# Linear attention on one core: q divided by its sums ahead of its split, y read from its bank, one k block between y's tiles

### Which function is being tuned?

```python
xn = _ln(x, ln_w, ln_b)
q = xn @ Wq + bq
k = xn @ Wk + bk + (1.0 - src_mask) * -1000000.0
q = jax.nn.softmax(q.reshape(b, t, h, dh), axis=-1)
k = jax.nn.softmax(k.reshape(b, t, h, dh), axis=1)
v = ((xn @ Wv + bv) * src_mask).reshape(b, t, h, dh)
att = jnp.einsum('bnhd,bnhl->bhdl', k, v)
y = jnp.einsum('bnhd,bhdl->bnhl', q, att).reshape(b, t, d)
scale, shift = jnp.split((silu(emb) @ W_emb + b_emb)[:, None, :], 2, axis=2)
hh = _ln(y, ln2_w, ln2_b) * (1.0 + scale) + shift
return x + silu(hh) @ W_out + b_out
```

### What does the change do?

The sums of a q tile are scaled by 2^-12 and inverted tile by tile on VectorE; GpSimd multiplies the exponentials in `q` by the result (`q_normalise`), and ScalarE takes the high half of the product (`q_high`). `y_out` is gone: y's statistics, its centring and the last batch's normalisation read the bank, and the next v product waits for the centring. The epsilon of y's variance is scaled to match. ScalarE's queue has its high halves of q behind later exponentials, and `att_low_across` behind the last of them. TensorE computes block 0 of the next batch's k between tiles 1 and 2 of y (in batch 1 it stood ahead of tile 3, in later ones behind y), and VectorE takes it between y's statistics.

```diff
 EXPONENT_BITS = 0x7F800000
+Q_SCALE = 2.0 ** 12
...
+            def q_normalise(i, t):
+                pool.wait_ge(qinv_ready, NT * i + t + 1)
+                head_view = q[:, t, :].rearrange("p (h d) -> p h d", h=H)
+                nc.gpsimd.tensor_tensor(head_view, head_view, q_inv[:, t, :].unsqueeze(2).to_broadcast([P, H, DH]),
+                                        ALU.mult).then_inc(qnorm_ready, 1)
             def q_low(i, t):
...
                     x_low(1, t)
-                for t in range(NT):
-                    q_low(0, t)
+                q_normalise(0, 0)
+                q_normalise(0, 1)
+                q_low(0, 0)
+                q_normalise(0, 2)
+                q_low(0, 1)
+                q_low(0, 2)
+                q_normalise(0, 3)
+                q_low(0, 3)
                 weight_low("o", wo_raw, wo_hi, wo_lo, wolo_ready)
...
                     h_low(i - 1, t)
-                for t in range(NT):
+                q_normalise(i, 0)
+                for t in range(NT):
+                    if i == B - 1 and t == 1:
+                        q_low(i, t)
+                        q_normalise(i, t + 1)
+                        continue
+                    if t + 1 < NT:
+                        q_normalise(i, t + 1)
                     q_low(i, t)
...
             def q_high(i, t):
-                act.wait_ge(qexp_ready, H * (NT * i + t + 1))
+                act.wait_ge(qnorm_ready, NT * i + t + 1)
                 nc.scalar.activation(q_split[:, t, :, HI, :], q[:, t, :].rearrange("p (h d) -> p h d", h=H), ACT.Copy).then_inc(qhi_ready, 1)
-            def q_exp_high(i, t):
-                q_exp(i, t)
-                q_high(i, t)
...
                 x_split_high(1, 3)
-                for t in range(3):
-                    q_exp_high(0, t)
+                q_exp(0, 0)
+                q_exp(0, 1)
+                q_high(0, 0)
+                q_exp(0, 2)
+                q_high(0, 1)
                 mask_penalty(1)
                 att_high(0)
-                q_exp_high(0, 3)
+                q_exp(0, 3)
+                q_high(0, 2)
                 att_low_across(0)
+                q_high(0, 3)
                 weight_hi("o", wo_raw, wo_hi)
...
                         v_high(i, t)
-                for t in range(NT):
-                    q_exp_high(i, t)
+                q_exp(i, 0)
+                q_exp(i, 1)
+                q_high(i, 0)
+                q_exp(i, 2)
+                q_high(i, 1)
+                q_exp(i, 3)
                 if i + 1 < B:
                     att_high(i)
+                q_high(i, 2)
+                q_high(i, 3)
+                if i + 1 < B:
                     att_low_across(i)
...
                 step(nc.vector.tensor_scalar(v_unscale, w_pow["v"], v_inv, 2.0 / X_SCALE, ALU.mult, ALU.mult))
-                nc.vector.tensor_scalar(v_eps, v_inv, v_inv, EPS * 2.0 ** 28, ALU.mult, ALU.mult).then_inc(bv_ready, 1)
+                nc.vector.tensor_scalar(v_eps, v_inv, v_inv, EPS * 2.0 ** 28 * Q_SCALE ** 2, ALU.mult, ALU.mult).then_inc(bv_ready, 1)
                 nc.vector.tensor_scalar(bv_all[:], bv_all[:], v_inv, 2.0 ** 14, ALU.mult, ALU.mult).then_inc(bv_ready, 1)
...
                 dve.wait_ge(ymv_ready, NT * j + t + 1)
-                nc.vector.scalar_tensor_tensor(out=yhat[:, t, :], in0=yhat[:, t, :], scalar=y_mv[:, t, 0:1], in1=mod_all[:, 0, :],
+                nc.vector.scalar_tensor_tensor(out=yhat[:, t, :], in0=HIGH[t][:], scalar=y_mv[:, t, 0:1], in1=mod_all[:, 0, :],
                                                op0=ALU.subtract, op1=ALU.mult).then_inc(centred_ready, 1)
...
                 nc.vector.tensor_reduce(q_sum[:, t, :], q[:, t, :].rearrange("p (h d) -> p h d", h=H), AX.X, ALU.add).then_inc(qsum_ready, 1)
-            def q_inverse(i):
-                dve.wait_ge(qsum_ready, NT * i + NT)
-                nc.vector.reciprocal(q_inv[:], q_sum[:]).then_inc(qinv_ready, 1)
+                dve.wait_ge(qsum_ready, 2 * (NT * i + t) + 1)
+                nc.vector.tensor_scalar(q_sum[:, t, :], q_sum[:, t, :], 1 / Q_SCALE, None, ALU.mult).then_inc(qsum_ready, 1)
+                dve.wait_ge(qsum_ready, 2 * (NT * i + t) + 2)
+                nc.vector.reciprocal(q_inv[:, t, :], q_sum[:, t, :]).then_inc(qinv_ready, 1)
...
-            def y_out(i, t):
+            def y_statistics(i, t):
                 dve.wait_ge(y_done, NT * i + t + 1)
-                nc.vector.tensor_tensor(yhat[:, t, :].rearrange("p (h d) -> p h d", h=H), HIGH[t][:].rearrange("p (h d) -> p h d", h=H),
-                                        q_inv[:, t, :].unsqueeze(2).to_broadcast([P, H, DH]), ALU.mult).then_inc(y_ready, 1)
-            def y_statistics(i, t):
-                dve.wait_ge(y_ready, NT * i + t + 1)
-                nc.vector.bn_stats(y_stats[:, t, :], yhat[:, t, :]).then_inc(ystat_ready, 1)
+                nc.vector.bn_stats(y_stats[:, t, :], HIGH[t][:]).then_inc(ystat_ready, 1)
...
                 q_total(0, 3)
-                q_inverse(0)
                 h_scaling()
...
                 k_biases(1, 1)
-                dve.wait_ge(qinv_ready, 1)
-                for t in range(NT):
-                    y_out(0, t)
+                for t in range(NT):
+                    y_statistics(0, t)
+                for t in range(NT):
+                    y_moment(0, t)
+                centred(0, 0)
+                centred(0, 1)
                 for t in range(NT):
                     x_statistics(2, t)
                 x_moments(2)
-                for t in range(NT):
-                    y_statistics(0, t)
-                for t in range(NT):
-                    y_moment(0, t)
             def second_body():
-                centred(0, 0)
-                centred(0, 1)
+                centred(0, 2)
                 v_out(1, 0)
-                centred(0, 2)
                 centred(0, 3)
...
                 centred(i - 1, 1)
-                k_out(i, 0)
                 centred(i - 1, 2)
...
                     result(i - 1, 1, LOW)
-                    q_inverse(i)
                     if i == 1:
...
                     q_total(i, 3)
-                    q_inverse(i)
-                dve.wait_ge(qinv_ready, i + 1)
                 if more:
-                    for t in range(NT):
-                        y_out(i, t)
-                        y_statistics(i, t)
-                    for t in range(NT):
-                        y_moment(i, t)
+                    y_statistics(i, 0)
+                    y_statistics(i, 1)
+                    y_moment(i, 0)
+                    y_moment(i, 1)
+                    k_out(i + 1, 0)
+                    y_statistics(i, 2)
+                    y_statistics(i, 3)
+                    y_moment(i, 2)
+                    y_moment(i, 3)
...
             def y_taken(t):
-                y_out(last, t)
                 y_statistics(last, t)
...
                 dve.wait_ge(yrstd_ready, last + t + 1)
-                nc.vector.tensor_scalar(yhat[:, t, :], yhat[:, t, :], y_mv[:, t, 0:1], y_rstd[:, t:t + 1], ALU.subtract,
+                nc.vector.tensor_scalar(yhat[:, t, :], HIGH[t][:], y_mv[:, t, 0:1], y_rstd[:, t:t + 1], ALU.subtract,
                                         ALU.mult).then_inc(lastnorm_ready, 1)
...
                 if i:
-                    pe.wait_ge(y_ready, NT * (i - 1) + t + 1)
+                    pe.wait_ge(centred_ready, NT * (i - 1) + t + 1)
                 elif t == 0:
...
             def body(i):
-                if i == 2:
+                if i >= 2:
                     k_products(i, range(1, NF))
-                elif i > 2:
-                    k_products(i)
                 for t in range(NT):
...
                         last_turn(0)
-                    elif i == 1 and t == NT - 1:
-                        k_products(2, (0,))
+                    elif i < B - 1 and t == 2:
+                        k_products(i + 1, (0,))
                     y_product(i, t)
```

More of the change, by code:

```diff
@@ L213, in attention_kernel @@
         attcross_ready = sem("attcross_ready")
-        y_ready, ystat_ready, ymv_ready = (sem(n) for n in ("y_ready", "ystat_ready", "ymv_ready"))
+        ystat_ready, ymv_ready = sem("ystat_ready"), sem("ymv_ready")
+        qnorm_ready = sem("qnorm_ready")
         h_ready, res_ready = sem("h_ready"), sem("res_ready")
@@ L1124, in first_body @@
                 k_biases(1, 1)
-                dve.wait_ge(qinv_ready, 1)
-                for t in range(NT):
-                    y_out(0, t)
-                for t in range(NT):
-                    x_statistics(2, t)
-                x_moments(2)
                 for t in range(NT):
@@ L1134, in first_body, with second_body @@
                     y_moment(0, t)
-            def second_body():
                 centred(0, 0)
                 centred(0, 1)
+                for t in range(NT):
+                    x_statistics(2, t)
+                x_moments(2)
+            def second_body():
+                centred(0, 2)
```

(1 more changed line is left out.)

### What did one profiled run look like?

One profiled execution on the slowest core, in us unless ns is written; L12 is line 12 of the kernel. 1 busy time (PEld: TensorE's weight loads), 2 busy tenths in 40 slices (PEclk: granted clock), 3 DMA queues, 4 the chain that ended last, 5 costly groups with the idle time before them and its releaser, 6 DMA issues.

```text
span 798.7 us, 14806 instructions
## 1 busy us (share of the span) xinstructions
PE 755.4 (95%) x5279; PEld 371.1 (46%) x5279; DVE 734.7 (92%) x1397; ACT 523.6 (66%) x1241; POOL 409.5 (51%) x408
## 2 busy tenths in 40 slices
PE   6997889899999999999999999999999999999977
PEld 3453344344544444454444445444444544444443
DVE  6899999899998999999999999999999999999897
ACT  5788574775847567585756758575675857574644
POOL 1664954554635446463545646354564635457532
PEclk9999999999999999999999999999999999999999
DMA  9884675867577775756767685676858567474542
GB/s 312 299 173 111 130 128 156 151 160 146 130 156 152 172 153 148 161 118 174 147 171 154 146 162 123 172 147 167 156 149 158 124 172 147 113 158 107 93 66 106
DMA packets 288195, 121.21 MB, mean 152 GB/s; under 512 B 263581, under 2 KB 264297, under 8 KB 288121
## 3 DMA queue, kind: packets, MB, share of 16 engines
q1 hardware_dynamic: 287984, 120.17, 66.5%
q10 hardware_dynamic: 136, 0.10, 0.0%
HBM read 38.38 MB, written 16.84 MB: 69 GB/s over the span
## 4 chain that ended last, share of the span: by engine, by line
DVE 59%; ACT 28%; issue 6%; PE 5%; DMA 2%; POOL 0%; DVEq 0%; ACTq 0%; SPq 0%; POOLq 0%
ACT q L651 15%; DVE v_split L979 6%; DVE yhat L994 5%; DVE kT L961 5%; DVE y_stats L1069 5%; ACT kq_split L655 5%; DVE yhat L1064 5%; DVE att_twice L1051 4%; DVE yhat L987 4%; DVE xh_split L814 3%; DVE xin L1059 3%; DVE v L974 3%; DVE x_stats L799 3%; DVE h L999 3%; ACT h L619 2%
## 5 line engine op out<-in xcount | busy, mean ns | idle before, releaser
L1305 PE MATMUL bank<-wq_hi,xT 128*128 128x512 f16 x512 | 157.1, 382 | 5.2 <-DVE v L974 5.1
L1305 PE MATMUL bank<-wo_hi,hT 128*128 128x512 f16 x512 | 156.1, 380 | 4.4 <-DMA hT<-xh_split 2.6
L1305 PE MATMUL bank<-wv_hi,xT 128*128 128x512 f16 x504 | 153.8, 382 | 3.5 <-DVE yhat L1064 3.5
L448 POOL TENSOR_TENSOR kq_split<-kT,kq_split 128x512 f16<-128x512 f32 x64 | 80.8, 1269 | 129.2 <-ACT kq_split L638 129.1
L1305 PE MATMUL bank<-xT,wk_hi 128*128 128x512 f16 x480 | 142.8, 379 | 0.0
L651 ACT ACTIVATE q<-q,q_bias 128x64 f32<-128x64 f32 x512 | 128.6, 334 | 16.5 <-DVE q_bias L1009 16.4
L631 ACT ACTIVATE kT<-kT,k_bias 128x512 f32<-128x512 f32 x64 | 45.7, 715 | 132.1 <-DVE k_bias L970 132.1
L452 POOL TENSOR_TENSOR kq_split<-q,kq_split 128x512 f16<-128x512 f32 x64 | 74.3, 1160 | 100.2 <-ACT kq_split L655 100.2
L444 POOL TENSOR_TENSOR xh_split<-h,xh_split 128x512 f16<-128x512 f32 x60 | 75.4, 1268 | 49.5 <-ACT xh_split L626 49.5
L1305 PE MATMUL bank<-wq_lo,xT 128*128 128x512 f16 x256 | 97.6, 381 | 0.0
L1305 PE MATMUL bank<-wo_lo,hT 128*128 128x512 f16 x256 | 97.3, 380 | 0.0
(11 more groups left out here) (203 smaller groups left out, 1376.0 us busy)
## 6 DMA issues: line engine op xcount, KB each, us to landing
xin<-in_x SPq DMA_DIRECT2D x15, 1024.0 KB, 5.3
out<-xin SPq DMA_DIRECT2D x15, 1024.0 KB, 5.0
mod_all<-mod_rows_scratch SPq DMA_DIRECT2D x15, 512.0 KB, 4.4
mask_raw<-in_mask_BxSx_fk SPq DMA_DIRECT2D x16, 256.0 KB, 5.6
xin<-in_L_cond_W_emb SPq DMA_DIRECT2D x2, 1024.0 KB, 14.6
xin<-in_x SPq DMA_DIRECT2D x4, 256.0 KB, 3.8
h<-in_L_cond_Wk SPq DMA_DIRECT2D x4, 256.0 KB, 5.7
q<-in_L_cond_Wv SPq DMA_DIRECT2D x1, 1024.0 KB, 8.6
```

The costliest lines, as they stand in the source:

```text
L448: nc.gpsimd.tensor_tensor(k_split[:, f, LO], kT[:, f, :], k_split[:, f, HI], ALU.subtract).then_inc(klo_ready, 1)
L1305: last = nc.tensor.matmul(dst, left, right, start=(n == 0), stop=(n == len(pairs) - 1))
```

### What were the times without the change?

| | us |
|---|---|
| median of 3 runs (800.86 to 801.61) | 800.88 |
| profiled execution | 800.67 |
| its span | 798.7 |
| TensorE (PE) busy | 755.4 (95%) |
| VectorE (DVE) busy | 734.7 (92%) |
| ScalarE (ACT) busy | 523.6 (66%) |
| GpSimd (POOL) busy | 409.5 (51%) |
| chain that ended last | DVE 59%, ACT 28%, issue 6%, PE 5%, DMA 2% |

### What was predicted before the run?

TensorE was taken to bound a steady batch almost alone, busy 47.04 of 48 us. From 800.9 us, 1.4 off over 14 batches and 0.5 off for the tail gave about 799 us, range 789 to 809.

### Faster or slower?

Run time went up by 0.65%.

| | before | after |
|---|---|---|
| median, us (4 runs each) | 800.99 | 806.4 (805.46 to 806.96) |
| profiled execution, us | 800.67 | 806.47 |
| its span, us | 798.7 | 804.7 |
| TensorE busy, us | 755.4 | 758.6 |
| VectorE busy, us | 734.7 | 716.8 |

The ratio is 1.0065, with a 95% interval of 1.0047 to 1.0082: slower by 0.65%. VectorE lost 17.9 us of work and the kernel still became longer. The sum of the attention product (`att_sum`) runs once a batch and makes a good milestone. The first fence is VectorE's timeline before, the second after (start, us, engine, operation), for batches 0, 1, 2, 14 and 15.

A forecast was written before the change was run, and what follows sets the result against it.

The forecast's parts named there:

- the sum: Whole kernel: 800.9 less 1.4 us for the steady batches and 0.5 for the tail, about 799 us.
- 14 steady batches: Steady batches: 1.7 us off and 1.5 to 1.6 on leave roughly 0.1 a batch, 1.4 us over 14.
- the tail: After the steady batches: y's statistics start earlier, tiles 2 and 3 come later through GpSimd; 0.5 us off.
- up to 2 us less: Tail: y's statistics start without the division, a gain of up to 2 us.
- about as much more: Tail: tiles 2 and 3 come later through GpSimd, about as much as the up to 2 us gained.
- 1.7 us off: Steady batch, from y to the next q: VectorE loses y's divisions, so the stretch gets about 1.7 us shorter.
- 1.5 to 1.6 on: Steady batch: through GpSimd's chain the fourth multiplication ends some 1.5 us later in its stretch; 1.5 to 1.6 on.
- the gap ahead of y: TensorE, steady batch: largest gap, 0.77 us, awaiting att_twice's cross copies; quicker multiplications would remove up to 0.8 us a batch.
- the early k block can't fill the gap: TensorE, steady batch: the early k block stands behind y's first two tiles, so cannot fill the gap ahead of y.
- The rival for slower: Steady batches: GpSimd's chain 0.7 us longer, y product waits 1.5 us in each of 14 batches, 809 us; slower 0.38.

### Why was the prediction wrong?

The forecast was 799 us, with 789 to 809 as the range; measured were 806.4. It lies in the range, but the forecast said faster and the kernel became slower. That it lies in the range is luck: what made it slower stands in no term of the sum.

**The main cause: a wait in batch 0, which the sum had no term for.** The forecast added up 14 steady batches and the tail. But the diff also moved the first two centrings of batch 0 from behind the x statistics of batch 2 to ahead of them. Before, the centrings began at 83.47 us and waited for nothing, as the modulation rows that they read had landed at 77.2. After, VectorE reached them at 77.0 and stood 6.5 us, for the rows landed only at 83.5; the x statistics and GpSimd's two roots, which nothing held up, stood behind the wait. From batch 0's attention sum to batch 2's it took 106.7 us and not 102.0: 4.7 of the 6.0 us. (Another 0.8 us came ahead of batch 0's sum, and 0.5 to 2.3 us in the experiments; its cause wasn't pursued.) With the x statistics ahead of the centrings alone the kernel took 800.53 us, beside 801.38 of the kernel before; with the rows loaded early, 800.31. With y of batch 0 copied out of its bank, so that TensorE didn't wait for the centring, it took 806.7: TensorE's 8.4 us wait was the most visible mark in the trace and not the cause.

With the x statistics first the stretch took 99.5 us, 2.5 less than before the change: without the wait the start gains. In that profile the rows also landed 2.6 us earlier than in the changed kernel. Where, with q's last sums moved as well, they landed only 1.3 us earlier, the stretch still took 101.3 us, 5.4 less than in the changed kernel, so about 4 us are the order's.

The rows were late in part through the change itself. Their store stands behind the last turn of q and was issued at 73.5 and not 69.4. With GpSimd's multiplications left out it was issued at 72.1, so they account for 1.4 of these 4.0 us. Where the other 2.6 come from wasn't tested. Another 1.8 us were added between the end of the store's issue and the issue of the load.

The failed step is thus the choice of what to count. "The sum" took the changed lines of the batch body for the whole change, and the lines of `first_body` weren't read against the DMA that the centring waits for.

**The tail was mis-sized.** The forecast was "up to 2 us less" by the missing division and "about as much more" through GpSimd. That is about nothing; the sum took 0.5 us off for it, without a working. From batch 14's sum to the end it took 80.1 us in place of 78.1, +2.0. The tail goes by when y of tile 2 starts, as from there to the end every kernel but the one with the k block put back (25.0) took 23.3 to 23.7 us. Counted from batch 14's sum it started at 54.4 us before and at 56.6 after. From tile 2 on the missing division bought about 0.25 us (23.7 and 23.45); the multiplications on tile 2's way cost 1.7 us (55.0 us without them, 56.6 with them), or more, as without them TensorE's granted clock was at 0.50 there and its output products took 1.2 us longer.

**Steady batches were right in size, in part by luck.** Forecast: 1.7 us off on the stretch from y to the next q, 1.5 to 1.6 on from there to y, together 0.1 a batch. Measured: 12 batches took 1.45 us less, 0.12 each. Taken from TensorE's first y product to VectorE's first q tile and from there to y, the stretches of 11 batches averaged 29.3 in place of 31.0 us and 17.2 in place of 15.6, that is 1.65 off and 1.55 on. On TensorE, which is busy nearly all of a batch, it looks otherwise: the stretch from y to the next q product grew, from 22.6 us to 22.9 in one batch and 23.7 to 24.1 in the next, and that from the q product to y fell from 23.9 to 23.1 or 23.3. What held the batch was another wait than the forecast named. The multiplications were quicker (1.06 us, not 1.39) and the gap ahead of y shrank from 0.77 to 0.2 or 0.3 us, but q tiles 2 and 3 reached TensorE late, and in every second batch it waited 0.8 to 1.2 us for them. With the multiplications left out this wait stayed as long, and a batch took 45.9 us in place of 46.4: they cost the gap ahead of y, and not the wait. ScalarE's new order of q's high halves is the likely cause of the wait, but was not tried alone. The forecast said that the early k block can't fill the gap. It can't fill the one ahead of y, but it covers this one: with the block put back where it was a batch took 48.1 us and the kernel 832.45 us.

**The rival for slower** (GpSimd's chain longer by 0.7 us, the y product waiting 1.5 us in each batch, 809 us) came near the time by another road, which is luck as well: in no steady batch did y's first tile wait longer than 0.63 us.

### What carries over to other kernels?

When an operation moves ahead of others in an in-order queue, look up every semaphore that it waits for, and when each comes; a wait that used to be covered by the work ahead of it holds up everything that is now behind it. Check the first batch and the last by themselves, as 12 steady batches gained 1.5 us here and one wait in the first lost 4.7. And test the most visible gap before repairing it: removing TensorE's 8.4 us wait gained nothing, and swapping two groups of VectorE's operations brought the kernel back to the time of before.

### What did the runs show of the hardware?

Small operations of VectorE are stretched beside GpSimd. The first fence is VectorE's timeline in the changed kernel, the second GpSimd's at the same time.

```profile
401.70 0.17 DVE L1047 TENSOR_SCALAR q_sum<-q_sum 128x8 f32<-128x8 f32 x1
...
403.36 1.01 DVE L1047 TENSOR_SCALAR q_sum<-q_sum 128x8 f32<-128x8 f32 x1
```

```profile
403.19 1.15 POOL L461 TENSOR_TENSOR kq_split<-q,kq_split 128x512 f16<-128x512 f32 x1
```

Eight columns took 0.17 us alone and 1.01 us when GpSimd's subtraction had begun first, and they ended at 404.37, with it at 404.34. So VectorE's scaling of the sums averaged 0.38 us, and `q_bias`, an operation of the same size, rose from 0.20 to 0.34. The Trainium skill, "SBUF — State Buffer", section "Who interferes with whom", says that a VectorE instruction in a 2-port mode and a GpSimd one use a pair of ports that whoever issues first holds for the whole instruction. By that rule, the trace agrees: the end of the small one is the end of the large one.

TensorE's clock fell during the long wait. In the stretches of the changed kernel (after each engine's busy us: granted clock, DMA share, GB/s) it was at 1.00 up to 76. It is at 0.50, the lower of its two levels (1.2 and 2.4 GHz), with TensorE idle and still when v begins after 8.4 us of idle time, and back at 1.00 from 88:

```profile
78.00:80.00 2.00, 0.00 (x0) 0.00 (x0) 0.00 (x0) 2.00 (x6) 2.00 (x3) 0.50 0.01 4
...
84.00:86.00 2.00, 1.70 (x5) 0.60 (x6) 2.00 (x4) 0.00 (x0) 0.00 (x0) 0.50 1.05 399
86.00:88.00 2.00, 2.00 (x8) 0.82 (x7) 1.97 (x8) 0.00 (x0) 0.17 (x2) 0.69 1.23 229
88.00:90.00 2.00, 2.00 (x11) 0.89 (x10) 1.74 (x3) 0.39 (x1) 1.92 (x6) 1.00 0.30 65
```

It issued 5 and 8 matmuls in the two stretches from 84 and 11 in the last. In the kernel before, 3.5 us of idle time at the same place were followed by a stretch at 0.50 as well (78 to 80). The two levels are those of the Trainium skill, "TensorE: Matmul & The Clock Gate", section "What's actually happening"; the trace's 0.50 and 1.00 agree.

The load of the modulation rows is not steady in time. Their last store ended on SyncE's queue at 76.0 in both the changed kernel and the one with the x statistics first, but the load behind it was issued at 79.1 in one and 77.3 in the other, and took 4.4 and 3.5 us. From the end of the store's issue to the load's issue it took 1.3 us before the change and in both kernels with the x statistics first, and 2.5 to 3.1 us in the others that have this load. Why was not tried.
